# Causal attention in a two-layer kernel: the keys of the next group of heads are issued one chunk per unit

### What is the reference?

```python
h = _rms(x, n1_w)
heads = lambda w_: (h @ w_.T).reshape(B, T, HEADS, HD).transpose(0, 2, 1, 3)
q = _rms(heads(wq), qn_w)
k = _rms(heads(wk), kn_w)
v = heads(wv)
scores = jnp.einsum('bhqd,bhkd->bhqk', q, k) * HD ** (-0.5)
scores = jnp.where(causal[None, None], scores, -jnp.inf)
attn = jax.nn.softmax(scores, axis=-1)
ao = jnp.einsum('bhqk,bhkd->bhqd', attn, v)...
```

### What was edited?

Before, the first unit of a group issues all eight chunks of the next group's keys (32 transfers) in one go. After, unit c of a group issues chunk c alone (4 transfers); the wait that protects the buffer stays in the first unit. The last group loads nothing in either.

```diff
-                    if c == 0 and g + 1 < GROUPS:
-                        sp.wait_ge(s_done, 2 * first[u])
-                        for kc in range(NC):
-                            load_k(g + 1, kc)
+                    if g + 1 < GROUPS:
+                        if c == 0:
+                            sp.wait_ge(s_done, 2 * first[u])
+                        load_k(g + 1, c)
                     sp.wait_ge(o_read, u + 1)
```

### What did one profiled run look like?

How to read it: one execution, slowest core, us unless ns; L and a number is a source line. 1 busy time by engine, 2 the same in 40 slices (tenths; PEclk the granted TensorE clock), 3 DMA queues, 4 the chain that set the end, 5 groups by cost and what they waited for, 6 DMA issues and landing times. The chain is left out here.

```text
span 2818.3 us, 36358 instructions
## 1 busy us (share of the span) xinstructions
PE 2492.2 (88%) x13932; PEld 1510.9 (54%) x13932; DVE 902.8 (32%) x2004; ACT 1496.5 (53%) x2164; POOL 429.0 (15%) x449
## 2 busy tenths in 40 slices
PE   5868579996977774999999999999995999999999
PEld 3656568884545553222222222222222888888888
DVE  3545512223736663211031012012012333433332
ACT  1222112221534443999989989999994332233322
POOL 0124500004613441100100010001001000000000
PEclk8989789998978886999999999999997999999999
DMA  5932266663201225411231031001004000000000
GB/s 198 430 116 75 80 226 228 239 232 92 70 28 61 77 77 128 104 40 43 65 86 43 22 95 51 11 19 42 12 7 160 9 23 23 23 23 23 23 8 8
DMA packets 109752, 233.78 MB, mean 83 GB/s; under 512 B 17260, under 2 KB 55404, under 8 KB 106748
## 3 DMA queue, kind: packets, MB, share of 16 engines
q1 hardware_dynamic: 103436, 214.68, 23.1%
q0 software_dynamic: 6144, 16.79, 1.9%
HBM read 133.89 MB, written 97.58 MB: 82 GB/s over the span
## 5 line engine op out<-in xcount | busy, mean ns | idle before, releaser
L1643 ACT ACTIVATE sm_prob<-sm_s 128x1024 f32<-128x1024 f32 (+3 forms) x1152 | 985.4, 1133 | 48.5 <-PE sm_s L1605 42.9
L1621 PE MATMUL sm_o<-sm_prob,s_vx 128*17 128x512 f32 (+3 forms) x4608 | 570.3, 567 | 19.8 <-POOL sm_prob L1585 9.1
L1605 PEld LDWEIGHTS sm_s<-sm_qst,sm_kst 50*128 50x128 f32 x2304 | 208.7, 185 | 590.6 <-ACT sm_prob L1643 522.6
L1605 PE MATMUL sm_s<-sm_qst,sm_kst 50*128 50x512 f32 (+3 forms) x2304 | 492.6, 467 | 36.9 <-DMA sm_qst<-shT 25.1
L1585 POOL TENSOR_SCALAR_AFFINE_SELECT sm_prob<-sm_prob 128x512 f32<-128x512 f32 x128 | 84.0, 656 | 906.7 <-ACT sm_prob L1643 906.7
L1656 DVE COPY sm_o_sb<-sm_o 128x512 f32<-128x512 f32 x32 | 22.0, 688 | 582.2 <-PE sm_o L1621 582.0
L1660 DVE RECIPROCAL sm_o_n<-sm_den 128x512 f32<-128x512 f32 x32 | 107.3, 3353 | 289.8 <-DMA sm_den<-den 289.8
L1621 PEld LDWEIGHTS sm_o<-sm_prob,s_vx 128*17 128x17 f32 x4608 | 76.9, 95 | 166.7 <-issue 125.6
L1901 ACT ACTIVATE f_ha<-f_up 128x512 f32<-128x512 f32 x96 | 57.4, 598 | 170.1 <-PE f_up L1827 170.0
L744 ACT ACTIVATE ex_hid<-ex_u,ex_w 128x256 f32<-128x256 f32 x78 | 32.7, 470 | 216.3 <-PE ex_u L705 216.3
L705 PE MATMUL ex_u<-ex_xT,ex_w 128*128 128x256 f32 x624 | 143.2, 383 | 0.0
(11 more groups left out here) (305 smaller groups left out, 3668.0 us busy)
## 6 DMA issues: line engine op xcount, KB each, us to landing
xs<-l_zeros SPq DMA_DIRECT2D x16, 2176.0 KB, 49.3
ex_w<-w2s SPq DMA_DIRECT2D x39, 640.0 KB, 5.8
ex_w<-in_w SPq DMA_DIRECT2D x39, 514.0 KB, 3.8
ex_xt<-xs SPq DMA_DIRECT2D x39, 256.0 KB, 2.7
xs<-ex_y SPq DMA_DIRECT2D x39, 256.0 KB, 2.4
kT<-pq_turned SPq DMA_DIRECT2D x8, 1024.0 KB, 4.2
qT<-pq_turned SPq DMA_DIRECT2D x8, 1024.0 KB, 4.1
sm_kst<-kT SPq DMA_DIRECT2D x64, 128.0 KB, 3.3
```

The lines of the kernel that those rows point to most:

```text
L1605: last = nc.tensor.matmul(ps_s[m % PAIRS][:, a, q0:], kst[64 * a:64 * a + 50, g % 2, pair, kc * CH + j * P:kc * CH + (j + 1) * P], qst[64 ...
L1621: last = nc.tensor.matmul(ps_o[u % 2][32 * h:32 * h + VW, q0:], vx[:, kc, j, (g * GH + h) * VW:(g * GH + h + 1) * VW], prob[:, n % RING, h ...
L1643: nc.scalar.activation(prob[:, n % RING, 2 * pair:2 * pair + 2, q0:], ps_s[(2 * n + pair) % PAIRS][:, :, q0:], ACT.Exp).then_inc(exp_done, 1)
```

### How fast was the old version?

| what | before |
|---|---|
| median time of 3 runs (lowest to highest) | 2819.27 us (2815.58 to 2820.18) |
| profiled execution: its own time, its span | 2820.29 us, 2818.3 us |
| PE busy over the span | 2492.2 us (88%) |
| ACT busy over the span | 1496.5 us (53%) |
| DVE busy over the span | 902.8 us (32%) |
| the exponentials (L1643, ACT), 1152 instructions | 985.4 us busy, 48.5 us idle before them |
| key loads (`sm_kst<-kT`), 64 + 64 issues | median 3.3 us to landing |

### What was predicted before the run?

The prediction took ScalarE's exponentials to set the attention's pace. Two waits at 5.2 us each, 10.4 us, off 2819.3 gave about 2809 us; it forecast 2809.3 us, between 2806.0 and 2814.0.

### Faster or slower?

Change in run time: -0.48%.

| what | before | after |
|---|---|---|
| median time (lowest to highest), 6 runs each | 2818.26 us (2813.87 to 2822.73) | 2804.23 us (2800.46 to 2808.89) |
| ratio after/before, 95% interval | | 0.9952 (0.9938 to 0.9967) |
| span of the profiled execution | 2818.3 us | 2800.6 us |
| exponentials (ACT L1643): busy, idle before | 985.4 us, 48.5 us | 984.9 us, 39.0 us |

The kernel is faster by about 13.5 us, with an interval of 9.3 to 17.5 us, as 2818.26 times the ratio gives it; the two medians lie 14.0 us apart.

What follows compares the result with a forecast made beforehand.

Steps and rivals of the forecast that it cites:

- Where it acts: Attention, start of second group: ScalarE sets the pace; waiting for the output bank stops TensorE 4.24 us and ScalarE 4.72.
- The 14.0 us that leave the place: Sync engine, group's first unit: 28 of 32 key issues no longer precede the denominators, 28/32 of 15.95 = 14.0 us.
- The margin of 10 us: Second group's fourth unit: copy would end about 1408.6, TensorE wants the bank at 1418.4, so the whole wait goes.
- The first group pays nothing: Start of first group, whose units start with other transfers: no wait counted, so no gain there.
- The 2.0 us added: Seven more units of three groups: 4 issues ahead of the denominators, 2.0 us each, hidden by long units or the margin.
- The price of one wait: Group starts: ScalarE busy 62.71 of 70 us with keys loaded, 67.90 without; each wait with its aftermath costs 5.2 us.
- the 10.4 of the sum: Second and third group starts: two waits saved, 2 x 5.2 = 10.4 us; first and fourth groups count nothing.
- The way to the other side: Three group starts: 2.0 us more each, old waits kept, about 2825 us; slower by over 0.2% given 0.02.

### Why the direction and the mechanism were right and the time was not

The main cause: before, the sync engine issued 32 key transfers in the first unit of a group, 15.95 us, ahead of that unit's denominators. Through the reciprocal and the copy behind it, this held back one of the two output banks, the one that the group's fourth unit needs, at the start of the second and third group. Those two units took 33.67 and 33.34 us before and 27.53 and 27.54 after: 11.9 us of the 13.5 measured. It was shown from both sides. With all 32 transfers kept together but issued behind the denominators, the kernel took 2808.22 us, ratio 0.995 (0.9933 to 0.9966) to the kernel before, as fast as the change within the intervals. With the change kept and 28 transfers of 32-byte rows put ahead of the denominators, it took 2819.35 us, ratio 0.9994 (0.9985 to 1.0004), the time of before.

- **Where it acts.** The forecast held that ScalarE sets the pace and that its only long stop near these places is this wait. That was right. In the profile before, the weight loads of the score matmuls waited for ScalarE 522.6 us in all, and the exponentials for TensorE only 42.9 us, 17.6 of these at the attention's start. Of the other 30 units only the first two of the first group changed by more than 0.3 us. They are 0.4 and 1.1 us longer in the profile after, where TensorE was granted 1.2 GHz for longer at the start of the attention.
- **The 14.0 us that leave the place,** 28 of the 32 issues. Right. The copy that frees the bank ended at 1422.6 before and at 1403.5 after; less the 5.4 us by which all came earlier, that is 13.7 us.
- **The margin of 10 us** between that copy and the matmuls that want the bank, so that the whole wait goes. Right: 9.4 us were left. With four chunks of keys in the first unit the denominators came about 6 us later than with one, and the kernel was as fast, 2804.75 us. So it is a margin that is used up or not, and no cost per transfer.
- **The first group pays nothing.** Right, but by 1.0 us, and partly by luck: the forecast gave no row for it. VectorE sat idle 26.84 us ahead of the reciprocal there, as long as in the second group (26.44), and the copy ended at 1166.8 where the matmuls wanted the bank at 1167.8. With all 32 transfers put back into the first unit of the first two groups only, TensorE did wait there, 0.6 us; the first group's fourth unit took 27.60 us and the second's 33.07, and the time lay about halfway, 2813.54 us, ratio 0.9973 (0.9963 to 0.9983).
- **The 2.0 us added,** four issues in each of seven more units of the three loading groups. They cost nothing that shows: from the second group on, the units that aren't held by the bank are as long in both traces, to 0.3 us.
- **The price of one wait, 5.2 us.** This is the step that failed: the term was too small. It was read as the difference of ScalarE's busy time in two windows of 70 us, one at the start of the third group with its wait and one at the start of the fourth without, 67.90 - 62.71. The wait cost 6.1 us in the second group and 5.8 in the third, from one unit's start to the next. The windows lay at unequal distances from the start of their groups, 12.0 and 5.5 us; with the window of the third group moved to 5.5 us too, ScalarE is busy there for 62.49 us (the row below), a difference of 5.4. And busy time isn't time lost: ScalarE is busy for only some 68 of 70 us when nothing holds it, so 5.4 us of lost work is 5.4 x 70/68 = 5.6 us of lost time. The fourth group wasn't undisturbed either: its second unit took 12.99 us where the third group's took 12.72, which hides another 0.3 us. That makes 5.9 us, the 5.8 of the third group within 0.1. The second group's wait, which was priced by the third's, cost 0.3 us more than that one; why isn't shown. The two waits are 1.5 us more than the 10.4 of the sum.
- **The time, 2809.3 us against 2804.23.** Of these 5.1 us, 1.5 are that term, 1.0 is the time of before, 2818.26 over six runs against the 2819.27 that the sum began with, 0.4 is that the forecast stood above its own sum (2819.3 - 10.4 is 2808.9), and 2.1 are not assigned; what they are stays open. They are less than runs differ by: the six times of the changed kernel span 8.4 us. The low bound of 2806.0 left 3.3 us for all of that together, which was too little.
- **The way to the other side,** in which the 2.0 us delay the denominators of unit after unit and the wait at the bank moves to a later one, didn't come. In the kernel after TensorE waits for the copy nowhere longer than 0.6 us.

The window of the kernel before at the start of the third group, moved to 5.5 us behind the group's first exponential (time, then busy time and count of PE, PEld, DVE, ACT and POOL, granted clock, DMA share, GB/s):

```profile
1638.52:1708.52 70.00, 63.79 (x464) 18.92 (x460) 19.23 (x16) 62.49 (x77) 8.82 (x14) 0.95 0.45 111
```

The two profiled executions differ by more, 17.7 us, and 7 of these lie ahead of the attention, where the code is the same. The row of the exponentials shows it (count, shortest, median and longest in ns, first and last start), first before, then after:

```profile
L1643 ACT ACTIVATE sm_prob<-sm_s x1152: 378/1152/1632, 1124.7 to 2139.4; 128x1024 f32<-128x1024 f32 x160, 128x768 f32<-128x768 f32 x16, 128x512 f32<-128x512 f32 x12, 128x256 f32<-128x256 f32 x4
```

```profile
L1643 ACT ACTIVATE sm_prob<-sm_s x1152: 377/1143/1593, 1117.7 to 2121.8; 128x1024 f32<-128x1024 f32 x160, 128x768 f32<-128x768 f32 x16, 128x512 f32<-128x512 f32 x12, 128x256 f32<-128x256 f32 x4
```

From first to last start it is 1014.7 us before and 1004.1 after, 10.6 us less: the two waits less the slower start, to 0.2 us. In the profiles of the six kernels of this study the first exponential begins between 1117.7 and 1126.4 us, whatever is changed behind it, so the 7.0 us are not the change's.

The Trainium skill, "DMA: Bandwidth & Descriptors", section "Rules for kernel authors", says that spreading transfers over several issuing engines brings no bandwidth and saves only the sequencer's issue time. No run here issued from another engine, so none tests that. What the 28 transfers of 32-byte rows show is what issue time can be worth: it alone, with almost no bytes, brought back the whole difference.

### What carries over to other kernels?

An engine that issues transfers in program order delays whatever stands behind them, so a prefetch that isn't urgent belongs behind the urgent small transfers of the same unit, or spread out; either gave the whole gain here (2808.22 and 2804.23 us). Before moving it, follow what it delays to the buffer that comes free late, and compare that time with the time at which the buffer is wanted. Inside the margin the move is worth nothing: the first group, 1.0 us on the right side, gained nothing from it. Beyond the margin a stop of 3 to 6 us cost more than itself. The price of a wait is read from the start of one unit to the start of the next, set against an undisturbed unit of the same size, and not from busy time in a window.

### What did the runs show of the hardware?

The issue of a key transfer took the sync engine's queue about 0.5 us whatever its bytes: 32 issues took 15.95 us with rows of 2048 bytes, and 16.3 us when 28 of them had rows of 32. Not every issue takes that long: the four of a unit's denominators took 1.18 us together.

A wait of TensorE of some microseconds costs more than its length. Windows of 8 us of the kernel before, around the wait of 4.24 us in the second group's fourth unit, which ends at 1422.63 (columns as above):

```profile
1410.00:1418.00 8.00, 7.89 (x56) 2.33 (x52) 1.35 (x1) 8.00 (x10) 0.00 (x0) 1.00 0.30 58
1418.00:1426.00 8.00, 3.76 (x20) 0.89 (x22) 4.51 (x5) 3.28 (x4) 0.63 (x1) 0.71 0.34 100
1426.00:1434.00 8.00, 7.76 (x60) 2.22 (x52) 0.93 (x1) 6.78 (x10) 1.27 (x2) 0.86 0.30 86
```

In the window with the idle stretch the mean granted clock is 0.71, a mix of 2.4 and 1.2 GHz, and right behind the stretch eight value matmuls take 1.91 us where they take 1.05 at 2.4 GHz. The Trainium skill, "TensorE: Matmul & The Clock Gate", Part 1, says that the clock goes back to 1.2 GHz after idle time and is released by activity; the trace agrees, with these rows. Waits of 4.24 us (the kernel before), 3.94 and 5.97 (with the 28 transfers of 32-byte rows) and 3.20 (with all 32 transfers put back in the first two groups only) lengthened their units by 6.1, 5.4, 8.0 and 5.5 us, that is by 1.5 to 2.3 us beyond the wait. A short one didn't: behind the wait of 0.64 us in the first group of that last kernel eight value matmuls took 1.05 us, and the unit was 0.1 us longer.

When the clock rises is not the same from one profiled execution to the next. Twelve-microsecond windows that begin 0.3 us behind the first exponential, first of the kernel before, then of the kernel after:

```profile
1125.00:1137.00 12.00, 10.91 (x76) 3.25 (x72) 0.69 (x1) 9.76 (x14) 3.18 (x5) 0.74 0.92 194
```

```profile
1118.00:1130.00 12.00, 11.27 (x64) 3.35 (x60) 0.69 (x1) 8.77 (x13) 2.56 (x5) 0.50 0.87 170
```

The work ahead of it is the same code; the mean granted clock was 0.74 in one and 0.50, 1.2 GHz throughout, in the other, and that is where the first two units lost 1.5 us. Why it rose later isn't shown.
